# Mixture stage of a four-layer kernel: expert loop written out on every engine, expert weights read in place

## The chip, the cores and the metric

The kernel runs on one core of one Trainium2 chip. The metric is the device time of one execution in microseconds; it is given as the median of the timed runs. A profiled execution gives a trace of each engine: TensorE (PE; its weight loads are PEld), VectorE (DVE), ScalarE (ACT), GpSimd (POOL) and SyncE (SP), which issues the DMAs.

## The reference

1024 tokens of width 256 pass four residual layers. The first three (experts chosen by token id, a feed-forward layer with spline weights, and cross attention) lie before the place of the change. The fourth is a mixture of 16 experts, computed densely, each token weighted by its router:

```python
def _L1_ffn_ref(x, sw1, swg, sw2, rw1, rwg, rw2, Wg, Wdown, Wup, biases):
    E, K = (16, 8)
    ...
    shared = x2 @ sw1.T * _sqrelu(x2 @ swg.T) @ sw2.T
    xl = x2 @ Wdown.T
    probas = jax.nn.sigmoid(x2 @ Wg.T)
    ...
    w_dense = jnp.zeros((T, E), x2.dtype).at[jnp.arange(T)[:, None], idx].add(p)
    acc = jnp.zeros_like(xl)
    for e in range(E):
        ye = xl @ rw1[e].T * _sqrelu(xl @ rwg[e].T) @ rw2[e].T
        acc = acc + w_dense[:, e:e + 1] * ye
    out = shared + acc @ Wup.T
```

The latent width is 64, an expert's hidden width 128.

## The kernel before, in words

Every engine has its own program, and semaphores order them. Matrix products keep float32 precision by splitting operands into a high and a low part.

The mixture stage works on *halves*: half k is 512 tokens (k % 2) of expert k // 2, 32 halves in all. Four buffers of each kind (`sq`, `hp`, `eh`, `el`; u = k % 4) go round, and the engines run ahead of each other by `LEAD` = 3 halves. For one half:

- TensorE, `gates_ups` (L1480): two matmuls into a gate bank and two into an `ups` bank, with weights from `e1s` (L1491, L1492). After that, in `expert_tensor` (L1503), the sum over experts with weights from `e2s` (L1516 with `eh`, L1517 with `el`).
- ScalarE, `expert_scalar` (L825): `rectify` (Relu of the gates into `sq`, L819), the copy of a scaled half into `eh` (recorded at the helper's line L629), `square` (L823). It rectifies half k + 3, copies half k and squares half k + 3, in this order.
- VectorE, `expert_vector` (L1193): `el = hp - eh` of half k (helper line L852), then `hidden` of half k + 3, the product of `sq` with the `ups` bank into `hp` (L1191). The subtraction reads two tensors in SBUF, the product one in SBUF and one in PSUM.
- GpSimd, `scale` (L616): multiplies `hp` by the router's weights `wb` of this expert, in place (L621).
- SyncE, `spread` (L452): broadcasts one row of router weights to all partitions of `wb` (two buffers); for expert e it waits until expert e - 2 is scaled.

So the way of one half is gates and ups (TensorE), `rectify` and `square` (ScalarE), `hidden` (VectorE), `scale` (GpSimd), `eh` (ScalarE), `el` (VectorE), sum (TensorE). TensorE starts the gates of half k + 5 behind the sum of half k, and ScalarE copies `eh` of half k + 2 behind `rectify` of half k + 5.

`expert_halves` (L365) gives the order on each engine: halves 0 to 3 written out, halves 4 to 23 in a hardware loop of five rounds of four halves, halves 24 to 31 written out. In the loop an expert's number is a register's value. The weights of all experts lie in `e1` and `e2`; before each expert VectorE copies its part to one of two staging buffers, `stage_in` into `e1s` (L1131, 256 columns) and `stage_out` into `e2s` (L1138, 128 columns), recorded as CAST. Four of these copies stand ahead of the router's work on VectorE, the other 28 between the halves.

In the last four halves TensorE also computes the shared expert's output, one part before each sum (`shared_out`, L1494).

Of the kernel before, what the change touches and what calls it, by code (L numbers as in the profile page):

```python
# [19 lines left out]
P = 128  # L20
T, D = 1024, 256
# [112 lines left out]
MOE0 = _n  # L134
# [10 lines left out]
def build(nc, x, ident, ctx_t, tok, cpw, table, stacked, upper, wq, bq, wkv, bkv, bv_t, wp, bp,  # L145
# [6 lines left out]
    with es:  # L152
# [10 lines left out]
        def sem(name):  # L163
# [110 lines left out]
        e1s = [place("C", f"e1s{n}", [P, 2, HID], FP32R) for n in range(2)]  # L274
        e2s = [place("C", f"e2s{n}", [P, 2, LAT], FP32R) for n in range(2)]
# [32 lines left out]
            "e1_in", "wrow_out", "wb_in0", "wb_in1", "stage_in", "stage_out", "out_done",  # L308
# [56 lines left out]
        def expert_halves(eng, step):  # L365

            for k in range(4):
                step(k, k // 2, k, True)
            with eng.Fori(1, NE // 2 - 2) as i:
                for u in range(4):
                    step(4 * i + u, 2 * i + u // 2, u, False)
            for k in range(2 * NE - 8, 2 * NE):
                step(k, k // 2, k % 4, False)

        def within(k):

            return not isinstance(k, int) or k < 2 * NE
# [5 lines left out]
        def _(sp):  # L387
# [64 lines left out]
            def spread(e, n, first):  # L452
                if not first:

                    sp.wait_ge(S["scaled"], 2 * (e - 1))
                sp.dma_start(wb[n][:, :], wrow[bass.ds(e, 1), :].broadcast_to((P, T))).then_inc(S[f"wb_in{n}"], 16)
# [13 lines left out]
        def _(pool):  # L470
# [145 lines left out]
            def scale(k, e, u, first):  # L616

                if u % 2 == 0:
                    pool.wait_ge(S[f"wb_in{u // 2}"], 8 * (e - u // 2) + 16)
                pool.wait_ge(S["drained"], drained(MOE0) + 2 * k + 1)  # L620
                pool.tensor_tensor(hp[u], hp[u], half(wb[u // 2][:, :], u % 2), ALU.mult).then_inc(S["scaled"], 1)  # L621

            expert_halves(pool, scale)
# [3 lines left out]
        def _(act):  # L627
# [185 lines left out]
            def rectify(k, u, first):  # L813

                act.wait_ge(S["filled"], MOE0 + 2 * k + 1)
                if not first:

                    act.wait_ge(S["drained"], drained(MOE0) + 2 * (k - 4) + 1)
# [6 lines left out]
            def expert_scalar(k, e, u, first):  # L825
                v, fresh = (u + LEAD) % 4, first and u + LEAD < 4
                if within(k + LEAD):
                    rectify(k + LEAD, v, fresh)
                act.wait_ge(S["scaled"], k + 1)
                if not first:  # L830
# [7 lines left out]
            for k in range(LEAD):  # L838
                rectify(k, k, True)
                square(k, k)  # L840
            expert_halves(act, expert_scalar)
# [6 lines left out]
        def _(dve):  # L848
# [278 lines left out]
            def stage_in(e, n, first):  # L1127
                if not first:

                    dve.wait_ge(S["filled"], MOE0 + 4 * (e - 1))  # L1130
                dve.tensor_copy(e1s[n][:, :, :], plain(e1[:, bass.ds(e, 1), :, :].rearrange("p o a b -> p (o a) b")))\  # L1131
                   .then_inc(S["stage_in"], 1)

            def stage_out(e, n, first):
                if not first:

                    dve.wait_ge(S["expert_sum"], 2 * (e - 1))
                dve.tensor_copy(e2s[n][:, :, :], plain(e2[:, bass.ds(e, 1), :, :].rearrange("p o a b -> p (o a) b")))\  # L1138
                   .then_inc(S["stage_out"], 1)
# [44 lines left out]
            def hidden(k, u, first):  # L1184
# [382 lines left out]
```

## Time and profile before

| what | value |
| --- | --- |
| timed runs, median of 3 | 560.2 us (559.97 to 562.21) |
| profiled execution, span | 557.9 us |
| busy: VectorE, TensorE, ScalarE, GpSimd | 451.8, 393.8, 346.0, 214.9 us |
| mixture's first scaling starts, its last sum ends | 479.90 us, 549.34 us |
| casts into `e1s` and `e2s` | 16 and 16 |

The span goes from the first to the last instruction of the profiled execution; the timed runs lie 2.3 us above it. Times inside the execution count from the span's start. Busy time includes what an instruction waits inside its own record. A record's end is its start plus its duration; records of one engine can overlap by some hundredths of a microsecond.

### The profile page before, as it was taken

Reading aid. Unit: us, or ns where it says so; the run is one execution under the profiler, and the core shown is the slowest. Engines: PE = TensorE matmul, PEld = TensorE weight load, DVE = VectorE, ACT = ScalarE, POOL = GpSimd, SP = SyncE. Lnnn points to the kernel's source line nnn. Section 1 sums busy time; section 2 is a strip of 40 time slices with the busy share of each in tenths; the row PEclk is TensorE's granted clock in tenths of the full one; section 3 lists DMA queues with packets and bytes.
Section 4 is the critical chain, followed back from the end, with each engine's and each line's share of the span. In section 5 each row is a group of like instructions: output and inputs, shape, how many; then the busy total and the mean of one; then the engine's idle time right before and its main releaser. Section 6 shows DMA issues by size and latency. Waiting matters only on the chain.

```text
span 557.9 us, 9708 instructions
## 1 busy us (share of the span) xinstructions
PE 393.8 (71%) x2802; PEld 292.5 (52%) x2828; DVE 451.8 (81%) x649; ACT 346.0 (62%) x574; POOL 214.9 (39%) x313
## 2 busy tenths in 40 slices
PE   1687888878999536766766667767665469776774
PEld 1476777757888532443444444444443468544454
DVE  5799986488734767987998888999997775899995
ACT  4455444612233347787888888888889442877771
POOL 2747732025200329242333333333333700576671
PEclk9989999899999776677677667777777587999999
DMA  8620000000000584789788888888888200433332
GB/s 307 243 75 2 1 1 1 0 2 0 1 1 1 139 155 75 136 156 160 136 157 157 156 152 155 156 157 157 157 156 153 38 1 1 152 116 113 118 108 76
DMA packets 146553, 56.19 MB, mean 101 GB/s; under 512 B 134992, under 2 KB 143056, under 8 KB 145888
## 3 DMA queue, kind: packets, MB, share of 16 engines
q1 hardware_dynamic: 146528, 55.87, 45.0%
q8 instruction: 13, 0.21, 0.1%
q14 instruction: 12, 0.10, 0.1%
HBM read 21.19 MB, written 1.11 MB: 40 GB/s over the span
## 4 chain that ended last, share of the span: by engine, by line
PE 26%; DVE 25%; issue 17%; ACT 15%; DMA 12%; POOL 3%; DVEq 1%; ACTq 1%; SPq 0%; POOLq 0%
DMA pT<-pu 10%; ACT pu L755 7%; DVE smax L1078 6%; PE psum L1234 5%; PE psum L1235 4%; PE psum L1236 4%; DVE pl L852 3%; PE psum L1402 3%; DVE prod L892 3%; PE psum L1365 3%; PE psum L1254 3%; DVE el L852 2%; ACT ph L629 2%; ACT sq L823 2%; POOL smax L360 2%
## 5 line engine op out<-in xcount | busy, mean ns | idle before, releaser
L755 ACT ACTIVATE pu<-psum,smax,qsh 128x1024 uint16<-128x1024 f32 x128 | 154.0, 1213 | 21.0 <-POOL smax L360 15.7
L1078 DVE TENSOR_REDUCE smax<-psum 128x1 f32<-128x1024 f32 x128 | 153.1, 1214 | 8.2 <-PE psum L1402 7.3
L1402 PE MATMUL psum<-kT,qT 128*128 128x512 bf16 x230 | 101.5, 527 | 66.4 <-ACT pu L755 51.5
L360 POOL TENSOR_SCALAR smax<-smax,nqsh 128x1 f32<-128x1 f32 x120 | 46.8, 390 | 130.3 <-DVE smax L1078 130.3
L1387 PEld LDWEIGHTS psum<-vint,pT 128*128 128x128 bf16 x1024 | 56.8, 107 | 63.8 <-issue 35.9
L621 POOL TENSOR_TENSOR hp<-hp,wb 128x512 f32<-128x512 f32 x32 | 46.8, 1483 | 56.2 <-DMA wb<-router_rows 37.2
L1052 DVE CAST pT<-pT 128x2048 bf16<-128x2048 uint16 x64 | 49.4, 772 | 22.5 <-DMA pT<-pu 21.8
L1387 PE MATMUL psum<-vint,pT 128*128 (+1 forms) x1024 | 55.8, 176 | 9.8 <-DVE pT L1052 9.7
L1402 PEld LDWEIGHTS psum<-kT,qT 128*128 128x128 bf16 x256 | 18.2, 110 | 71.9 <-ACT pu L755 55.7
L852 DVE TENSOR_TENSOR pl<-prod,ph 128x512 fp32r<-128x512 f32 x32 | 40.6, 1269 | 15.1 <-ACT ph L629 15.1
L629 ACT ACTIVATE ph<-prod 128x512 fp32r<-128x512 f32 x32 | 20.2, 632 | 43.1 <-DVE prod L892 42.3
L892 DVE TENSOR_TENSOR prod<-gate_s,psum 128x512 f32<-128x512 f32 x34 | 23.1, 679 | 26.0 <-PE psum L1236 17.0
L1254 PE MATMUL psum<-idf,xn 128*128 128x128 f32 x64 | 14.3, 411 | 27.0 <-DVE xn L870 25.4
L672 ACT ACTIVATE gate_s<-psum 128x512 f32<-128x512 f32 x34 | 20.2, 594 | 21.0 <-PE psum L1236 21.0
L629 ACT ACTIVATE qT<-psum 128x512 bf16<-128x512 bf16 x34 | 20.2, 596 | 16.4 <-PE psum L1365 16.4
L498 POOL TENSOR_TENSOR gate_s<-gate_s,mask 128x512 f32<-128x512 f32 x16 | 19.9, 1246 | 26.6 <-ACT gate_s L672 26.6
L819 ACT ACTIVATE sq<-psum 128x512 f32<-128x512 f32 x32 | 18.9, 591 | 15.8 <-PE psum L1492 15.8
L1516 PE MATMUL psum<-eh,e2s 128*128 128x512 f32 x32 | 14.3, 446 | 19.4 <-DVE el L852 19.4
L1254 PEld LDWEIGHTS psum<-idf,xn 128*128 128x128 f32 x64 | 12.4, 218 | 28.2 <-DVE xn L870 16.1
L1491 PE MATMUL psum<-xlh,e1s 128*128 128x512 f32 x64 | 25.8, 403 | 1.8 <-DVE e1s L1131 1.3
L755 ACT ACTIVATION_READ_ACCUMULATOR pu<-psum,smax,qsh 128x1 f32 x128 | 26.8, 209 | 0.0
L1492 PE MATMUL psum<-xll,e1s 128*128 128x512 f32 x64 | 25.2, 394 | 0.0
(217 smaller groups left out, 1063.5 us busy)
## 6 DMA issues: line engine op xcount, KB each, us to landing
wb<-router_rows SPq DMA_DIRECT2D x16, 512.0 KB, 3.6
cps<-in_cpw SPq DMA_DIRECT2D x3, 1024.0 KB, 12.5
X<-in_x SPq DMA_DIRECT2D x2, 512.0 KB, 4.0
craw<-in_ctx_t SPq DMA_DIRECT2D x1, 1024.0 KB, 7.9
tab<-in_table SPq DMA_DIRECT2D x1, 1024.0 KB, 10.4
side<-in_upper SPq DMA_DIRECT2D x1, 1024.0 KB, 14.5
e1raw<-in_rwg_t SPq DMA_DIRECT2D x2, 512.0 KB, 10.5
e1raw<-in_rw_t SPq DMA_DIRECT2D x2, 512.0 KB, 10.0
```

Source lines behind the costliest of these rows:

```text
L360: eng.tensor_scalar(smax[t % 4][:, 1:2], smax[t % 4][:, 0:1], nqsh[n][:, t:t + 1], LOG255, ALU.mult, ALU.add).then_inc(S["maxed"], 1)
L621: pool.tensor_tensor(hp[u], hp[u], half(wb[u // 2][:, :], u % 2), ALU.mult).then_inc(S["scaled"], 1)
L629: act.activation(o, i, ACT.Copy, **k).then_inc(S[name], 1)
L755: act.activation(part(pu, n, t), scores[slot(n, t)], ACT.Exp, bias=smax[t % 4][:, 1:2], scale=qsh[n % 3][:, t:t + 1], accum_out=zsum[n % 3 ...
L852: dve.tensor_tensor(o, plain(a), plain(b), ALU.subtract).then_inc(S[name], k)
L892: dve.tensor_tensor(prod[j % NH][:, :], gate_s[j % NH][:, :], bank[b % RING], ALU.mult).then_inc(S["drained"], 1 + b - n)
L1052: dve.tensor_copy(p[:, :], p[:, :].bitcast(U16)).then_inc(S["pT_ready"], 1)
L1078: dve.reduce_max(smax[t % 4][:, 0:1], scores[slot(n, t)], AX.X).then_inc(S["reduced"], 1)
L1234: pe.matmul(o, lhs[0], rhs[0], start=start, stop=False, skip_group_check=not group)
L1254: mm = pe.transpose(bank[n % RING][:, t * P:(t + 1) * P], src[:, 4 * h + t, k * P:(k + 1) * P], idf[:, :])
L1387: mm = pe.matmul(mixed[:, t * HD:(t + 1) * HD], p[:, c * P:(c + 1) * P], vint[:, c, bass.ds(h * HD, HD)], start=c == 0, stop=c == NT - 1)
L1402: mm = pe.matmul(scores[slot(n, t)][:, b * HALF:(b + 1) * HALF], qT[n % 3][:, t * P:(t + 1) * P], kT[n % 3][:, b * HALF:(b + 1) * HALF], s ...
```

## The change

The staging buffers and their copies go, TensorE reads `e1[:, e, m, :]` and `e2[:, e, :, :]` themselves, and the loop over halves is written out for all 32 halves on TensorE, VectorE, ScalarE and GpSimd, and for the 16 broadcasts on SyncE. Waits on `stage_in` and `stage_out` go; TensorE gets one wait on `e1_low` (GpSimd's part of `e1`) ahead of the first gates. All other waits ask for the same counts as before.

```diff
-        e1s = [place("C", f"e1s{n}", [P, 2, HID], FP32R) for n in range(2)]
-        e2s = [place("C", f"e2s{n}", [P, 2, LAT], FP32R) for n in range(2)]
...
-        def expert_halves(eng, step):
-            for k in range(4):
-                step(k, k // 2, k, True)
-            with eng.Fori(1, NE // 2 - 2) as i:
-                for u in range(4):
-                    step(4 * i + u, 2 * i + u // 2, u, False)
-            for k in range(2 * NE - 8, 2 * NE):
-                step(k, k // 2, k % 4, False)
+        def expert_halves(step):
+            for k in range(2 * NE):
+                step(k, k // 2, k % 4)
...
-            spread(0, 0, True)
-            spread(1, 1, True)
-            with sp.Fori(1, NE // 2) as i:
-                spread(2 * i, 0, False)
-                spread(2 * i + 1, 1, False)
+            for e in range(NE):
+                if e >= 2:
+                    sp.wait_ge(S["scaled"], 2 * (e - 1))
+                sp.dma_start(wb[e % 2][:, :], wrow[e:e + 1, :].broadcast_to((P, T))).then_inc(S[f"wb_in{e % 2}"], 16)
...
-            dve.wait_ge(S["e1_low"], 4)
-            dve.wait_ge(S["moe_low"], 7)
-            for n in range(2):
-                stage_in(n, n, True)
-                stage_out(n, n, True)
...
-            def expert_vector(k, e, u, first):
-                if u % 2 and within(k + 2) and not (first and u == 1):
-                    stage_out(e + 1, 1 - u // 2, False)
+            def expert_vector(k, e, u):
                 dve.wait_ge(S["expert_high"], k + 1)
-                if not first:
+                if k >= 4:
                     dve.wait_ge(S["expert_sum"], k - 3)
                 sub(el[u], hp[u], eh[u], "expert_low")
                 if within(k + LEAD):
-                    hidden(k + LEAD, (u + LEAD) % 4, first and u + LEAD < 4)
-                if u % 2 == 0 and within(k + 6):
-                    stage_in(e + 3, 1 - u // 2, False)
+                    hidden(k + LEAD, (u + LEAD) % 4)
...
-                if u % 2 == 0:
-                    pe.wait_ge(S["stage_in"], e + 1)
...
-                    pe.matmul(o, e1s[u // 2][:, m, :], half(xlh[:, :], u % 2), start=True, stop=False)
-                    pe.matmul(o, e1s[u // 2][:, m, :], half(xll[:, :], u % 2), start=False, stop=True).then_inc(S["filled"], 1)
+                    pe.matmul(o, e1[:, e, m, :], half(xlh[:, :], k % 2), start=True, stop=False)
+                    pe.matmul(o, e1[:, e, m, :], half(xll[:, :], k % 2), start=False, stop=True).then_inc(S["filled"], 1)
...
-                w = e2s[u // 2][:, :, :].rearrange("p a b -> p (a b)")
+                w = e2[:, e, :, :].rearrange("p a b -> p (a b)")
...
+            pe.wait_ge(S["e1_low"], 4)
```

How VectorE's instructions stand in the program: two halves of the loop's body before (`el` and `hp` are the tiles of the text above, numbers behind a name are buffers; REGISTER_ALU and ISA rows compute registers for the waits and addresses).

```order
L852 TENSOR_TENSOR el_201<-hp_193,eh_197 128x512 [waits expert_sum]
L1185 REGISTER_ALU
L1186 ISA [waits squared]
L1191 TENSOR_TENSOR hp_196<-sq_192,psum 128x512 [waits expert_high,expert_low,filled]
L1130 ISA
L1131 ISA [waits filled]
L1131 COPY e1s_176<-e_171 128x256
L1137 REGISTER_ALU
L1138 ISA [waits expert_sum]
L1138 COPY e2s_178<-e_172 128x128
L1196 REGISTER_ALU
L1198 REGISTER_ALU [waits expert_high]
```

And the same place of the changed program (a line of its file stands 17 to 37 lines higher up):

```order
L835 TENSOR_TENSOR el_197<-hp_189,eh_193 128x512 [waits expert_sum,expert_high]
L1154 TENSOR_TENSOR hp_192<-sq_188,psum 128x512 [waits expert_high,filled,expert_low,squared]
L835 TENSOR_TENSOR el_198<-hp_190,eh_194 128x512 [waits expert_sum,expert_high]
L1154 TENSOR_TENSOR hp_189<-sq_185,psum 128x512 [waits expert_high,filled,expert_low,squared]
L835 TENSOR_TENSOR el_199<-hp_191,eh_195 128x512 [waits expert_sum,expert_high]
```

Behind a product into `hp` the next instruction is now the next `el`; before, after every second one, two casts stood there.

GpSimd's scalings in the loop before (`wb_187` and `wb_188` are the two broadcast buffers):

```order
L620 ISA [waits wb_in0]
L621 TENSOR_TENSOR hp_193<-hp_193,wb_187 128x512 [waits drained]
L620 ISA
L621 TENSOR_TENSOR hp_194<-hp_194,wb_187 128x512 [waits drained]
L620 ISA [waits wb_in1]
L621 TENSOR_TENSOR hp_195<-hp_195,wb_188 128x512 [waits drained]
```

And in the changed program:

```order
L604 TENSOR_TENSOR hp_189<-hp_189,wb_183 128x512 [waits drained,wb_in0]
L604 TENSOR_TENSOR hp_190<-hp_190,wb_183 128x512 [waits drained]
L604 TENSOR_TENSOR hp_191<-hp_191,wb_184 128x512 [waits drained,wb_in1]
L604 TENSOR_TENSOR hp_192<-hp_192,wb_184 128x512 [waits drained]
L604 TENSOR_TENSOR hp_189<-hp_189,wb_183 128x512 [waits drained,wb_in0]
```

The scalings keep their order and their waits; only the register instructions between them are gone. TensorE's listing has 1394 rows before and 1475 after, VectorE's 411 and 403, ScalarE's 295 and 324.

## Rows read from the trace of the kernel before

**Rows 1.** The head of the profile page.

```profile
span 557.9 us, 9708 instructions
```

**Rows 2.** Stretches: length; busy PE, PEld, DVE, ACT, POOL; granted clock, DMA share, GB/s.

```profile
460.00:470.00 10.00, 10.00 (x44) 8.50 (x44) 6.56 (x39) 2.46 (x4) 0.00 (x0) 0.66 0.00 0
...
500.00:520.00 20.00, 14.62 (x58) 9.99 (x56) 20.00 (x29) 14.86 (x29) 14.52 (x10) 1.00 0.35 124
```

**Rows 3.** Groups by form, 475 to 545 us: busy us, mean ns, idle before.

```profile
L1138 DVE CAST e2s<-e 128x128 fp32r x10 | 13.0, 1302 | 0.0
...
L1131 DVE CAST e1s<-e 128x256 fp32r x10 | 7.9, 787 | 0.0
```

**Rows 4.** The two casts' lines over the whole execution.

```profile
L1138 DVE CAST e2s<-e x16: 220/1300/1308, 460.5 to 543.8; 128x128 fp32r x10, 128x128 fp32r<-128x128 f32 x6
L1131 DVE CAST e1s<-e x16: 283/786/1208, 460.3 to 535.4; 128x256 fp32r x10, 128x256 fp32r<-128x256 f32 x6
```

**Rows 5.** Timeline of VectorE, one round of the loop: start, duration.

```profile
502.64 0.68 DVE L852 TENSOR_TENSOR el<-hp,eh 128x512 fp32r<-128x512 f32 x1
...
503.84 0.68 DVE L852 TENSOR_TENSOR el<-hp,eh 128x512 fp32r<-128x512 f32 x1
...
505.04 0.79 DVE L1131 CAST e1s<-e 128x256 fp32r x1
505.75 1.30 DVE L1138 CAST e2s<-e 128x128 fp32r x1
506.97 0.68 DVE L852 TENSOR_TENSOR el<-hp,eh 128x512 fp32r<-128x512 f32 x1
```

**Rows 6.** Timeline of GpSimd, same round: first scaling, then both as one row.

```profile
504.00 1.68 POOL L621 TENSOR_TENSOR hp<-hp,wb 128x512 f32<-128x512 f32 x1 [1.36 <-DVE hp L1191]
...
504.00 2.96 POOL L621 TENSOR_TENSOR hp<-hp,wb 128x512 f32<-128x512 f32 x2 [1.36 <-DVE hp L1191]
```

**Rows 7.** Timeline of GpSimd (scalings 1 and 2, 2 and 3) and VectorE, loop's head.

```profile
479.90 2.57 POOL L621 TENSOR_TENSOR hp<-hp,wb 128x512 f32<-128x512 f32 x2 [37.15 <-DMA wb<-router_rows]
...
481.12 3.04 POOL L621 TENSOR_TENSOR hp<-hp,wb 128x512 f32<-128x512 f32 x2
...
481.86 1.15 DVE L852 TENSOR_TENSOR el<-hp,eh 128x512 fp32r<-128x512 f32 x1
```

**Rows 8.** Timeline of TensorE: a sum in the loop, the stage's last two sums.

```profile
503.38 0.50 PE L1516 MATMUL psum<-eh,e2s 128*128 128x512 f32 x1 [1.19 <-DVE el L852]
...
547.57 0.40 PE L1516 MATMUL psum<-eh,e2s 128*128 128x512 f32 x1
...
548.94 0.40 PE L1517 MATMUL psum<-el,e2s 128*128 128x512 f32 x1
```

**Rows 9.** Timeline of ScalarE, same round.

```profile
504.69 0.60 ACT L819 ACTIVATE sq<-psum 128x512 f32<-128x512 f32 x1 [1.08 <-PE psum L1492]
505.19 0.62 ACT L629 ACTIVATE eh<-hp 128x512 fp32r<-128x512 f32 x1
...
506.23 0.59 ACT L819 ACTIVATE sq<-psum 128x512 f32<-128x512 f32 x1
```

**Rows 10.** Timeline of GpSimd and SyncE's queue; landing times of all 16 broadcasts.

```profile
495.34 2.97 POOL L621 TENSOR_TENSOR hp<-hp,wb 128x512 f32<-128x512 f32 x2 [1.36 <-DVE hp L1191]
...
498.48 0.34 SPq L456 DMA_DIRECT2D wb<-router_rows  x1
...
DMA to landing us min/median/max: 3.3/3.6/4.9
```

**Rows 11.** VectorE behind the first casts; GpSimd's last work on `e1`; instruction queue.

```profile
463.13 0.43 DVE L1149 TENSOR_REDUCE prob<-psum 128x128 f32<-128x256 f32 x1 [2.07 <-PE psum L1452]
...
434.90 7.85 POOL L595 TENSOR_TENSOR e<-e1raw,e 64x1024 fp32r<-64x1024 f32 x3
...
q8 instruction: 13, 0.21, 0.1%
```

**Rows 12.** A piece of the chain that ended last: a 512-column matmul before the stage.

```profile
465.83 0.43 PE psum L1234
```

More of the change, by code:

```diff
@@ L823, in square, with expert_scalar @@
                 act.activation(sq[u], sq[u], ACT.Square).then_inc(S["squared"], 1)
-            def expert_scalar(k, e, u, first):
-                v, fresh = (u + LEAD) % 4, first and u + LEAD < 4
+            def expert_scalar(k, e, u):
+                v = (u + LEAD) % 4
                 if within(k + LEAD):
-                    rectify(k + LEAD, v, fresh)
+                    rectify(k + LEAD, v)
                 act.wait_ge(S["scaled"], k + 1)
-                if not first:
+                if k >= 4:
                     act.wait_ge(S["expert_low"], k - 3)
@@ L838, in _ @@
             for k in range(LEAD):
[L839 removed]
+                rectify(k, k)
                 square(k, k)
[L841 removed]
+            expert_halves(expert_scalar)
             for h in range(2):
@@ L1501, in shared_out, with expert_tensor @@
                         both(s2h, s2l, ALL), t == 0, False, group=False)
-            def expert_tensor(k, e, u, first):
-                if within(k + LEAD + 1):
-                    gates_ups(k + LEAD + 1, e + (u % 2 + LEAD + 1) // 2, (u + LEAD + 1) % 4, False)
-                else:
-                    shared_out(k + LEAD + 1 - 2 * NE)
-                if u % 2 == 0:
-                    pe.wait_ge(S["stage_out"], e + 1)
+            def expert_tensor(k, e, u):
+                ahead = k + LEAD + 1
+                if within(ahead):
+                    gates_ups(ahead, ahead // 2, ahead % 4)
+                else:
+                    shared_out(ahead - 2 * NE)
                 pe.wait_ge(S["expert_low"], k + 1)
-                begin = first and u < 2
-                last = not within(k + 2)
-                w = e2s[u // 2][:, :, :].rearrange("p a b -> p (a b)")
-                o = bank[4 + u % 2]
-                pe.matmul(o, w, eh[u], start=begin, stop=False, skip_group_check=True)
-                pe.matmul(o, w, el[u], start=False, stop=last, skip_group_check=True).then_inc(S["expert_sum"], 1)
+                w = e2[:, e, :, :].rearrange("p a b -> p (a b)")
+                o = bank[4 + k % 2]
+                pe.matmul(o, w, eh[u], start=k < 2, stop=False, skip_group_check=True)
+                pe.matmul(o, w, el[u], start=False, stop=not within(k + 2), skip_group_check=True).then_inc(S["expert_sum"], 1)
+            pe.wait_ge(S["e1_low"], 4)
             for k in range(LEAD + 1):
-                gates_ups(k, k // 2, k, True)
-            expert_halves(pe, expert_tensor)
+                gates_ups(k, k // 2, k)
+            expert_halves(expert_tensor)
             pe.wait_ge(S["acc_low"], 2)
```

47 lines of the change are left out of this document (16 added, 31 removed).

## The prediction

> **What bounds the kernel now.** The page first: the span is 557.9 us [rows 1]. The timed runs have a median of 560.2 us, so 2.3 us lie around the span; I sum against the span and take the same difference off the median. About 2.8 us (0.5%) is what a measurement of this kernel can tell from no change.
>
> Then the stretches of the mixture stage. From 500 to 520 us VectorE is busy for all of its 20.00 us, while TensorE, ScalarE and GpSimd show 14.5 to 14.9 us and the granted clock is 1.00, the 2.4 GHz level [rows 2]. So VectorE looks like the bound. But busy is not the same as working, and the groups say so: the cast into `e2s` moves half as many elements as the one into `e1s` and takes 1302 ns against 787 [rows 3]. Line by line, the shortest of the same casts took 220 and 283 ns [rows 4]; these ran ahead of the loop, while GpSimd was idle. In the loop the casts wait for something inside their records.
>
> The timeline shows what. In one expert's round of VectorE [rows 5] and GpSimd beside it [rows 6], with all ends worked out as start plus duration:
> - `el` runs 503.84 to 504.52. GpSimd's first scaling starts at 504.00 by its record and ends at 505.68, 1.16 us after `el`'s end.
> - The cast into `e1s` stands from 505.04 and ends at 505.83, 0.15 us after that scaling. The second scaling ends at 506.96, 1.13 us after this cast's end.
> - The cast into `e2s` stands from 505.75 and ends at 507.05, 0.09 us after the second scaling. The next `el` starts at 506.97.
>
> The two engines never work at once, except beside the product into `hp` (L1191), which has one operand in PSUM. `el` behaves as the casts do: at the head of the loop it starts at 481.86 and ends at 483.01, which is 0.54 us after the second scaling's end (482.47), and the third scaling ends at 484.16, 1.15 us behind it [rows 7]. So the round of 4.33 us (502.64 to 506.97) is the sum of turns at one shared resource, and two of its turns are the casts. Two scalings, each with a cast behind it, are followed by `el`, product, `el`, in which GpSimd stands idle 1.36 us for the product.
>
> **The change part by part.** *Casts.* Thirty-two go, 28 of them between the halves. Their own work in the loop is only 0.15 + 0.09 us per expert. What counts is the place they held: while `e1s` and then `e2s` wait, `el` cannot be reached on VectorE, and GpSimd takes two turns running. Without them VectorE's order is `el`, product, `el`, product. Each `el` then waits for one scaling at most, and each scaling for one `el`: one half costs 1.16 + 0.54 = 1.70 us, one expert 3.40 us.
>
> This holds if `el` is already waiting when a scaling ends. From the end of an `el` (503.32) to TensorE's sum is 0.06 us (503.38) [rows 8]; the gates that follow let ScalarE start `Relu` at 504.69, `eh` at 505.19, done at 505.81 [rows 9]. So the `el` two halves later can stand ready 2.49 us after this one's end. In the new rhythm it gets its turn 2 x 1.70 - 0.54 = 2.86 us after it. Spare: 0.37 us, with no register instruction of the old loop taken off.
>
> *Other engines in the new rhythm.* ScalarE repeats every 1.54 us per half (504.69 to 506.23) [rows 9], under 1.70. TensorE's 14.62 us in 20 [rows 2] become a share of 0.73 x 4.33 / 3.40 = 0.93. Both fit, with little room.
>
> *Broadcasts of `wb`.* A row is fetched when the expert two before is scaled. GpSimd ended a pair at 498.31, SyncE issued at 498.48, and landing takes 3.6 us in the median [rows 10]: 3.77 us. GpSimd now wants it after 2 x 1.70 + 0.54 = 3.94 us. That fits by 0.17 us; the issue may come earlier still, as SyncE's register work goes. Cost taken: nothing; at the longest landing (4.9 us) it is a rival below.
>
> *Things at nothing.* Four of the casts stand ahead of the loop; VectorE waits 2.07 us behind them for the router's matmuls, which hides them before and after [rows 11]. TensorE's new wait on `e1_low` is over long before: GpSimd's last work on `e1` ends near 442.7 [rows 11], before the router is even computed; behind that wait stand all gate matmuls. Reading weights in place changes an address, not the size of a load. The written-out code has to be fetched: the instruction queue moved 13 blocks in the whole kernel [rows 11]. TensorE's listing grows by 81 rows on 1394, a block or two. Lower bound nothing (the straight parts of the kernel run today without a fetch on the chain); upper bound two blocks at 4.9 us, the longest transfer of the stage. I take nothing.
>
> *Sum.* The first scaling starts at 479.90 as before, since it waits for a broadcast [rows 7]. The cast that stood between the first two scalings is gone: the second ends 0.15 us earlier (482.47 - 0.15), at 482.3, and `el` of half 0 at 482.84 (before: 483.01). Half 30 ends its `el` at 482.84 + 30 x 1.70 = 533.84. In the tail TensorE took from half 30's sum (547.57) to the last one's end (549.34) 1.77 us [rows 8]; starting 0.06 us after the `el` this gives 535.7. Against 549.34 that is 13.6 us, rounded down to 13.5: a span of 544.4 and a time of **546.7 us**.
>
> **A rule beside the row.** The rows give 0.54 us for an `el` and 1.16 us for a scaling, each from the other's end [rows 6, 7]. The Trainium skill (SBUF — State Buffer, section SBUF: two separate sides) says why they exclude each other: VectorE and GpSimd share a port pair under an exclusive lock, held for the whole instruction by whichever starts first, and a VectorE instruction with two SBUF inputs takes it against a GpSimd one that reads SBUF. The trace agrees on the exclusion. By a measurement further on in the same section the loser starts about 115 ns after the other's end; if each turn were a full record and such a gap, this change would gain nothing, and 0.54 and 1.16 us, both shorter than the free records, speak against that here.
>
> **The rivals.**
> - *The pairs stay.* The rhythm has a second form: GpSimd a half ahead, two scalings running. Then the next `el` is ready 2.49 us after the last one's end, but the first scaling of the pair ends at 505.68, 2.36 us after it, and the second takes the turn. The round is 2.36 + 1.16 + 0.54 = 4.06 us; saved 0.27 x 15 = 4.1 us, time 556.1. For it: it is what runs today. Against: today it starts from a cast that lets a scaling pass `el` at 484.16, and no cast is left to do so. A delay of over 0.37 us on ScalarE or TensorE would bring it about.
> - *The broadcasts bind.* At 4.9 us of landing each, two experts take 0.17 + 4.9 + 1.16 + 0.54 + 1.16 = 7.93 us: 3.97 each, saved 5.4, time 554.8. For it: the spare is 0.17 us. Against: 4.9 was one extreme, the median is 3.6.
> - *Whole records add up.* If turns do not overlap in the records, a half costs 0.68 + 2.57/2 = 1.97 us: saved 30 x (2.165 - 1.97) = 5.9, time 554.3. Against it stand 0.54 and 1.16. A further gap at each handover of about 0.1 us would take the rest away: no change. By the Trainium skill's 115 ns (the section above) it would be 2.2 us a half, no gain.
> - *No sharing at all.* If the casts alone were at fault, the loop from `el` to `el` binds: 2.49 + 0.68 = 3.17 us an expert, saved 17, time 543. Against: `el` at 481.86 waits in its own record.
> - *TensorE slows.* From 460 to 470 us the granted clock was 0.66 after a stretch in which the engine had waited much and run the router's narrow matmuls [rows 2]; at the 1.2 GHz level a 512-column matmul took 0.43 us [rows 12]. Six a half make 2.58 us against 2.165 now: 30 x 0.42 = 12.5 us lost, time 573. It decides from 0.36 us a matmul. Against: the clock is 1.00 all through this stage, and the engine gets busier, not idler.
>
> **How the numbers follow.** Alternating turns 0.64 (own range 545.5 to 549: turns of 1.13 + 0.54 take 0.9 us off; 0.05 us more at each turn or a few late broadcasts add 2), pairs stay 0.14, broadcasts 0.06, whole records 0.05, no sharing 0.04, no change by gaps 0.04, TensorE slows 0.03. Faster by over 0.5%: 0.64 + 0.14 + 0.06 + 0.05 + 0.04 = 0.93; within 0.04; slower 0.03. The range goes from the lower end of the likeliest, a little under it, to the pairs' time: 544.5 to 556.2; it leaves out no sharing, no change and the slow clock, 0.11, and some of the edges.
>
> **What would show it.** Right: an expert's round of 3.40 us; no casts; `el` records of about 1.15 us, each ending 0.54 us after a scaling's end, one by one; GpSimd without idle time in the stage and its records near 1.70 us; ScalarE above 0.9 busy; the last sum of TensorE near 536. Wrong: rounds of 4.06 us with two scalings running and GpSimd idle behind them (pairs), GpSimd idle for `wb` (broadcasts), `el` of 0.68 us beside a running scaling (no sharing), or a granted clock under 1.00 after 480 us.

## The result and the profile after

The changed kernel takes 547.4 us, the median of four runs (546.16 to 548.59), against 560.1 us for the kernel before, four runs next to it (559.97 to 562.21). The ratio is 0.9761 with a 95% interval of 0.9738 to 0.9785: faster by 12.7 us. The forecast was 546.7 us.

The head of the page of the changed kernel, with the line on instruction fetches:

```profile
span 544.1 us, 9326 instructions
...
PE 398.2 (73%) x2802; PEld 293.0 (54%) x2828; DVE 434.4 (80%) x617; ACT 347.8 (64%) x574; POOL 221.6 (41%) x313
...
q8 instruction: 13, 0.21, 0.2%
```

This execution took 546.16 us, 2.1 us more than its span. The instruction queue moved 13 blocks as before [rows 11]; the written-out code needed no further one.

Its stretches, with the columns of [rows 2]:

```profile
460.00:470.00 10.00, 10.00 (x52) 8.38 (x51) 5.79 (x36) 3.60 (x6) 0.00 (x0) 0.83 0.00 0
500.00:520.00 20.00, 19.21 (x72) 12.24 (x70) 18.51 (x24) 18.90 (x36) 19.03 (x13) 1.00 0.41 146
```

In the stage no engine is busy for the whole 20 us now. TensorE, ScalarE and GpSimd, all under 15 us before, stand at 18.9 to 19.2. The clock of 1.00 is the 2.4 GHz level.

The groups of GpSimd and VectorE, 481 to 537 us (columns as in [rows 3]), show what the busy time is made of:

```profile
L604 POOL TENSOR_TENSOR hp<-hp,wb 128x512 f32<-128x512 f32 x30 | 48.4, 1637 | 3.1 <-DMA wb<-router_rows 3.0
L835 DVE TENSOR_TENSOR el<-hp,eh 128x512 fp32r<-128x512 f32 x31 | 31.4, 1012 | 3.8 <-ACT eh L612 0.2
L1154 DVE TENSOR_TENSOR hp<-sq,psum 128x512 f32<-128x512 f32 x29 | 19.6, 675 | 0.0
```

The casts are gone, and `el` has grown from 0.68 us, its usual record in the loop before [rows 5], to a mean of 1012 ns: it now waits inside its record, once in every half, where before the casts did. The product, with one operand in PSUM, keeps its 675 ns.

The timeline of VectorE, two `el` with a product between them, and after it GpSimd's scalings beside them, where a row with x2 holds two in succession:

```profile
488.37 0.97 DVE L835 TENSOR_TENSOR el<-hp,eh 128x512 fp32r<-128x512 f32 x1
489.27 0.67 DVE L1154 TENSOR_TENSOR hp<-sq,psum 128x512 f32<-128x512 f32 x1
490.07 0.98 DVE L835 TENSOR_TENSOR el<-hp,eh 128x512 fp32r<-128x512 f32 x1
```

```profile
487.49 1.31 POOL L604 TENSOR_TENSOR hp<-hp,wb 128x512 f32<-128x512 f32 x1 [0.40 <-DMA wb<-router_rows]
...
487.49 3.01 POOL L604 TENSOR_TENSOR hp<-hp,wb 128x512 f32<-128x512 f32 x2 [0.40 <-DMA wb<-router_rows]
...
488.76 3.44 POOL L604 TENSOR_TENSOR hp<-hp,wb 128x512 f32<-128x512 f32 x2
```

Start plus duration gives the turns. A scaling ends at 488.80, `el` at 489.34 (0.54 later), the next scaling at 490.50 (1.16 later), the next `el` at 491.05 (0.55), the next scaling at 492.20 (1.15). One by one, 1.70 us a half. The first `el` needed this copy of ScalarE, done at 488.34, 0.46 us ahead of the scaling's end:

```profile
487.71 0.63 ACT L612 ACTIVATE eh<-hp 128x512 fp32r<-128x512 f32 x1
```

The last sum ends at 534.21 us:

```profile
533.82 0.39 PE L1469 MATMUL psum<-el,e 128*128 128x512 f32 x1
```

From the first scaling to there are 534.21 - 477.75 = 56.46 us; before they were 549.34 - 479.90 = 69.44 [rows 7, 8]. So the stage gives 12.98 us. The two spans differ by 13.9 us; the other 0.9 lies outside the stage. The first scaling came 2.15 us earlier, behind a stretch with a granted clock of 0.83 against 0.66 [rows 2], and the output behind the last sum took 9.86 us against 8.60, again with another clock, here first after and then before:

```profile
535.00:544.00 9.00, 4.56 (x24) 0.81 0.35 117
```

```profile
549.00:558.00 9.00, 3.34 (x26) 0.98 0.35 117
```

Over all traces of this study the first scaling starts between 477.75 and 482.18 us, and from the last half's scaling to the end pass 12.7 to 14.7 us (where GpSimd does it), in no order that goes with what was changed. So each kernel below is compared by its time, and by the stretch from the first to the last scaling's start, which the line of the scalings shows. For the changed kernel it is 52.2 us, for the kernel before 64.5:

```profile
L604 POOL TENSOR_TENSOR hp<-hp,wb x32: 1272/1738/1752, 477.8 to 530.0; 128x512 f32<-128x512 f32 x32
its engine sat idle before it (us, times) until:
  DMA wb<-router_rows: 38.5, 10
```

Of the 38.5 us, 35.5 are the wait ahead of the first scaling; nine late broadcasts share the other 3.0. Eight of the nine cost nothing: GpSimd idles for up to 0.43 us there (0.40 in the rows above), and in that time `el` has its turn of 0.54 us anyway. Across these eight, every second scaling starts 3.39 to 3.42 us after the one before. The ninth was late by more than a turn of `el`, and there the distance is 3.71 us, 0.3 us lost:

```profile
504.84 6.42 POOL L604 TENSOR_TENSOR hp<-hp,wb 128x512 f32<-128x512 f32 x4 [0.71 <-DMA wb<-router_rows]
```

### The profile page after: what moved, and what is told of

Same layout as the page of the kernel before. It is cut to its first block, busy times and chain, and to the rows that moved or that the text cites. A ratio compares the mean times of both kernels' runs of the same rounds, so it can differ in the third digit from the quotient of the medians.

```text
span 544.1 us, 9326 instructions
## 1 busy us (share of the span) xinstructions
PE 398.2 (73%) x2802; PEld 293.0 (54%) x2828; DVE 434.4 (80%) x617; ACT 347.8 (64%) x574; POOL 221.6 (41%) x313
## 4 chain that ended last, share of the span: by engine, by line
PE 25%; DVE 23%; DMA 16%; issue 14%; ACT 13%; POOL 8%; SPq 0%; ACTq 0%; DVEq 0%; POOLq 0%
DMA pT<-pu 9%; ACT pu L738 8%; DVE smax L1061 6%; POOL hp L604 5%; PE psum L1191 5%; DMA wb<-router_rows 5%; PE psum L1192 4%; PE psum L1193 4%; DVE pl L835 4%; PE psum L1359 3%; PE psum L1322 3%; DVE prod L875 3%; PE psum L1211 3%; ACT ph L612 2%; DMA toki<-in_tok 2%
## 5 line engine op out<-in xcount | busy, mean ns | idle before, releaser
L1359 PE MATMUL psum<-kT,qT 128*128 128x512 bf16 x230 | 99.7, 519 | 66.6 <-ACT pu L738 52.1
L358 POOL TENSOR_SCALAR smax<-smax,nqsh 128x1 f32<-128x1 f32 x120 | 48.1, 401 | 127.8 <-DVE smax L1061 127.8
L604 POOL TENSOR_TENSOR hp<-hp,wb 128x512 f32<-128x512 f32 x32 | 50.9, 1615 | 38.6 <-DMA wb<-router_rows 38.5
L1344 PE MATMUL psum<-vint,pT 128*128 (+1 forms) x1024 | 57.3, 176 | 9.4 <-DVE pT L1035 8.5
L835 DVE TENSOR_TENSOR el<-hp,eh 128x512 fp32r<-128x512 f32 x32 | 32.4, 1011 | 4.1 <-ACT eh L612 0.4
L1446 PE MATMUL psum<-xlh,e 128*128 128x512 f32 x64 | 25.4, 398 | 0.5 <-DVE prod L875 0.5
L1447 PE MATMUL psum<-xll,e 128*128 128x512 f32 x64 | 25.2, 394 | 0.0
L1193 PE MATMUL psum<-hh,w3l 128*128 128x512 f32 x64 | 25.2, 394 | 0.0
```

Of the source, the lines that this page charges most:

```text
L358: eng.tensor_scalar(smax[t % 4][:, 1:2], smax[t % 4][:, 0:1], nqsh[n][:, t:t + 1], LOG255, ALU.mult, ALU.add).then_inc(S["maxed"], 1)
L604: pool.tensor_tensor(hp[u], hp[u], half(wb[e % 2][:, :], k % 2), ALU.mult).then_inc(S["scaled"], 1)
L835: dve.tensor_tensor(o, plain(a), plain(b), ALU.subtract).then_inc(S[name], k)
L1193: return pe.matmul(o, lhs[1], rhs[0], start=False, stop=stop, skip_group_check=not group)
L1344: mm = pe.matmul(mixed[:, t * HD:(t + 1) * HD], p[:, c * P:(c + 1) * P], vint[:, c, bass.ds(h * HD, HD)], start=c == 0, stop=c == NT - 1)
L1359: mm = pe.matmul(scores[slot(n, t)][:, b * HALF:(b + 1) * HALF], qT[n % 3][:, t * P:(t + 1) * P], kT[n % 3][:, b * HALF:(b + 1) * HALF], s ...
```

## The experiments

Each starts from the changed kernel. "Stage" is the time between the starts of the first and the last scaling, in the profiled execution; an expert's period is the distance from a scaling to the next but one in the steady rhythm (for the changed kernel the mean from the third scaling on; with every fourth half on VectorE half a round of four halves). Each ratio is to the kernel before, run next to it on the same chip.

| kernel | median us | ratio to before, 95% | stage us | expert us |
| --- | --- | --- | --- | --- |
| before | 560.1 | | 64.5 | 4.33 |
| changed | 547.4 | 0.9738 to 0.9785 | 52.2 | 3.43 (mean) |
| both casts back | 559.8 | 0.9972 to 1.0015 | 64.6 | 4.33 |
| casts into `e1s` only | 558.4 | 0.9940 to 0.9972 | 62.9 | 4.20 |
| casts into `e2s` only | 557.3 | 0.9927 to 0.9963 | 61.5 | 4.15 |
| copies from PSUM | 547.2 | 0.9741 to 0.9804 | 52.2 | as changed |
| copies from SBUF | 558.2 | 0.9951 to 0.9990 | 63.9 | 4.21 |
| scaling of 16 columns | 540.5 | 0.9606 to 0.9686 | 46.8 | 3.13 |
| `el` of 16 columns | 545.1 | 0.9695 to 0.9770 | 50.7 | irregular |
| every fourth half on VectorE | 552.7 | 0.9835 to 0.9885 | | 3.83 |
| three buffers for `wb` | 555.8 | see below | 61.6 | 4.15 |
| three buffers, idle time filled | 546.4 | 0.9723 to 0.9759 | 51.8 | 3.40 |
| one extra matmul | 548.5 | 0.9760 to 0.9879 | 52.2 | as changed |
| four extra matmuls | 548.9 | 0.9754 to 0.9808 | 53.9 | 4.15 for two |

**Both casts back, loop written out.** The staging buffers and casts return at their old places:

```diff
+                if k % 2 and k > 1 and within(k + 2):
+                    stage_out(e + 1)
                 dve.wait_ge(S["expert_high"], k + 1)
...
                     hidden(k + LEAD, (u + LEAD) % 4)
+                if k % 2 == 0 and within(k + 6):
+                    stage_in(e + 3)
...
-                    pe.matmul(o, e1[:, e, m, :], half(xlh[:, :], k % 2), start=True, stop=False)
+                    pe.matmul(o, e1s[e % 2][:, m, :], half(xlh[:, :], k % 2), start=True, stop=False)
```

> The changed kernel with all 32 casts back: the loop stays written out on every engine, TensorE takes its weights from the staging buffers again. Theory (the casts' places in the order of turns cost the time, the written-out loop is worth nothing): a round of 4.2 to 4.35 us, scalings again in running pairs, GpSimd idle about 1.3 us behind each pair, time 558 to 561 us. Rival (the gain comes from the loop being written out, without register and branch instructions): round 3.43 us, time 546 to 549 us. In between would mean that both have a part.

Measured: 559.76 us, no difference from before. GpSimd's timeline, two successive rounds:

```profile
502.27 2.91 POOL L606 TENSOR_TENSOR hp<-hp,wb 128x512 f32<-128x512 f32 x2 [1.43 <-DVE hp L1174]
506.60 2.91 POOL L606 TENSOR_TENSOR hp<-hp,wb 128x512 f32<-128x512 f32 x2 [1.43 <-DVE hp L1174]
```

The round is 4.33 us again, a running pair and an idle stretch, as in [rows 6]. Writing out the loop is worth nothing by itself; the whole gain comes with the casts and the waits on them.

**One cast alone.** The casts into `e1s` come back without those into `e2s`, and the other way round.

> The changed kernel with only the 256-column casts into e1s back (16 of them, 12 behind a product in even halves); the sum's weights are read in place. Theory (turns): a single cast behind the product lets GpSimd take a second scaling before the next el; after it el, product, el run with GpSimd idle for the product, and an expert costs 0.54 + 1.16 + 0.15 + 1.13 + 0.5 + 0.68 = 4.16 us against 3.43: nearly the whole loss is back, 555.5 to 558.5 us. Rival A (each cast costs its own work): 0.15 us an expert, 549 to 550 us. Rival B (the loss is shared between the two casts by the time that their records stand, 0.79 against 1.30 us): 0.38 of 12.7 us, near 552 us.

> The changed kernel with only the 128-column casts into e2s back (behind the product of even halves, ahead of the el of odd ones); the gates' weights are read in place. Theory (turns): the same as with the other cast alone, since it stands at the same place, 0.06 us an expert cheaper: 4.10 us, 555 to 558 us. Both single casts together would then be worth some 19 us apart and only 12.7 us at once. Rival A (own work): 0.09 us an expert, 548.5 to 549.5 us. Rival B (shared by the records): 0.62 of 12.7 us, near 555 us.

Measured: 558.42 and 557.25 us. GpSimd with the casts into `e1s`, and then with those into `e2s`:

```profile
501.60 2.91 POOL L605 TENSOR_TENSOR hp<-hp,wb 128x512 f32<-128x512 f32 x2 [1.29 <-DVE hp L1166]
505.80 2.91 POOL L605 TENSOR_TENSOR hp<-hp,wb 128x512 f32<-128x512 f32 x2 [1.29 <-DVE hp L1166]
```

```profile
500.37 2.86 POOL L605 TENSOR_TENSOR hp<-hp,wb 128x512 f32<-128x512 f32 x2 [1.29 <-DVE hp L1166]
504.52 2.86 POOL L605 TENSOR_TENSOR hp<-hp,wb 128x512 f32<-128x512 f32 x2 [1.29 <-DVE hp L1166]
```

The rounds are 4.20 and 4.15 us, expected 4.16 and 4.10. Taken alone, either kind of cast costs 10 to 11 of the 12.7 us, though one copies half as many columns as the other. By these times, removing one of the two from the old kernel would have brought 2.3 or 3.4 us (560.7 for before on that chip); only removing both changes the rhythm.

Why one cast costs nearly as much as two stands in the rows beside the first of the scalings with casts into `e2s`:

```profile
500.37 1.62 POOL L605 TENSOR_TENSOR hp<-hp,wb 128x512 f32<-128x512 f32 x1 [1.29 <-DVE hp L1166]
501.35 0.72 DVE L1114 CAST e2s<-e 128x128 fp32r<-128x128 f32 x1
501.41 0.62 ACT L613 ACTIVATE eh<-hp 128x512 fp32r<-128x512 f32 x1
```

The scaling ends at 501.99 and the cast at 502.07, but `eh` too ends only at 502.03: the next `el`, which needs it, comes too late for its turn with or without the cast. In the steady rhythm of both kernels `eh` ends 0.03 to 0.06 us behind the first scaling of each pair. Once the pairs run they go on by themselves; below, a kernel without any cast does the same with the same 4.15 us. So a cast is needed to bring the pairs about, not to keep them. Beyond that, the casts into `e1s` cost some 0.05 us an expert and those into `e2s` nothing that these rows show.

**A copy that shares nothing, and one that does.** VectorE makes 15 copies (the expectations say 16) of 256 columns into a tile that nobody reads, at the same place with the same waits, once from the product's PSUM bank and once from `e1` in SBUF:

```diff
                 if within(k + LEAD):
+                    if k % 2 == 0:
+                        dve.wait_ge(S["filled"], MOE0 + 2 * (k + LEAD) + 2)
...
+                        dve.tensor_copy(spare[e % 2][:, :], ups[(u + LEAD) % 4][:, 0:2 * HID]).then_inc(S["dummy"], 1)
                     hidden(k + LEAD, (u + LEAD) % 4)
```

> The changed kernel plus 16 copies of 256 columns on VectorE, one ahead of the product in each even half, from the product's own bank in PSUM to a spare tile that nobody reads. Theory (turns): no operand pair that excludes GpSimd, and its 0.3 to 0.4 us fit beside the running scaling (1.16 us, of which the product takes 0.68): 546.5 to 549 us. Rival (VectorE's busy time binds): 16 times 0.35, 551 to 554 us. A second way to be wrong: the copy makes el miss its turn, then near 556 us.

> As the copies from PSUM, same place, same size and same waits, but the 256 columns come from e1 in SBUF. Theory (turns): the copy waits for the running scaling's end; the product behind it then runs with GpSimd idle, and the next el goes ahead of the next scaling: an expert costs about 0.54 + 1.16 + 0.15 + 0.68 + 0.68 + 1.16 = 4.37 us against 3.43, time 557 to 562 us. Rival (VectorE's busy time, own work): the same or less than from PSUM, since the copy's own work was 0.28 us ahead of the loop: 547 to 553 us.

Measured: 547.22 and 558.24 us. The copies' lines, from PSUM and from SBUF:

```profile
L1167 DVE COPY spare<-psum x15: 409/411/411, 481.6 to 529.5; 128x256 f32<-128x256 f32 x15
```

```profile
L1167 DVE COPY spare<-e x15: 1373/1382/1386, 482.8 to 541.7; 128x256 f32<-128x256 f32 x15
```

The same 256 columns cost nothing from PSUM and 11 us from SBUF, where the record is 0.97 us longer: the copy waits for the running scaling, and the product behind it runs with GpSimd idle. This is the plainest evidence that VectorE's busy time is not the bound. The Trainium skill (SBUF — State Buffer, section SBUF: two separate sides) names the resource: copies between SBUF tensors can enter a mode that takes the port pair shared with GpSimd. The runs agree on which operations exclude each other; they don't show the port.

**The two partners of the exclusion made small.** GpSimd scales 16 of 512 columns of each half (the scaling of the others is left out); and, in another kernel, `el` is formed for 16 columns from half 4 on (the low part of the others is left out):

```diff
-                pool.tensor_tensor(hp[u], hp[u], half(wb[e % 2][:, :], k % 2), ALU.mult).then_inc(S["scaled"], 1)
+                pool.tensor_tensor(hp[u][:, 0:16], hp[u][:, 0:16], half(wb[e % 2][:, :], k % 2)[:, 0:16], ALU.mult).then_inc(S["scaled"], 1)
```

```diff
-                sub(el[u], hp[u], eh[u], "expert_low")
+                n = HALF if k < 4 else 16
+                sub(el[u][:, 0:n], hp[u][:, 0:n], eh[u][:, 0:n], "expert_low")
```

> The changed kernel with GpSimd scaling only 16 of each half's 512 columns; the scaling of the other columns is left out. Theory: turns shrink to some 0.6 + 0.1 us, and what binds next is the way from el over sum, gates, Relu and eh to the el two halves later, 3.17 us, with ScalarE's 1.54 us a half close by: 1.585 us a half against 1.714, 31 times 0.13 = 4 us less, 543 to 544.5 us; el's records fall to 0.68 us. Rival (TensorE or another engine binds already, not the turns): 546.5 to 548 us. Rival (VectorE and GpSimd hardly matter beyond each other: next bound far away): under 541 us.

> The changed kernel with the subtraction el cut to 16 of 512 columns from half 4 on; the low part of the other columns is left out (old values stay). GpSimd scales all columns. Theory (turns): el's turn shrinks from 0.54 to about 0.1 us, a half would cost 1.25 us by turns, and the way from el to el or ScalarE binds: 1.5 to 1.6 us a half, 541 to 544.5 us; GpSimd's records, 1.74 us now, fall to 1.2 to 1.3 us, the same as its turn. Rival (a scaling simply takes 1.6 to 1.7 us, GpSimd is the bound with 0.95 busy): records stay at 1.6 or more, 546.5 to 548 us.

Measured: 540.49 and 545.08 us. With small scalings, the stretch from 500 to 520 us (columns as in [rows 2]):

```profile
500.00:520.00 20.00, 20.00 (x78) 13.37 (x77) 16.68 (x26) 20.00 (x39) 2.62 (x12) 1.00 0.44 161
```

The time lies in the range of the second rival (under 541 us), but its next bound far away is not what the rows show: ScalarE is busy without a gap, and a half takes 3.13 / 2 = 1.565 us, near ScalarE's own 1.54 [rows 9]. I had put 1.585 us, for the way from `el` to `el`: 0.6 us too much over the stage. The kernel came out 3 us faster than expected; the stage lost 5.4 us instead of 4 (1.1 of them at the first three distances, for which the estimate had nothing), and the other 1.5 us lie outside it. With a small `el`, GpSimd's scalings:

```profile
L604 POOL TENSOR_TENSOR hp<-hp,wb x32: 1260/1297/1745, 478.8 to 529.4; 128x512 f32<-128x512 f32 x32
its engine sat idle before it (us, times) until:
  DMA wb<-router_rows: 44.2, 10
```

The median record falls from 1738 to 1297 ns. So a quarter of GpSimd's busy time in the changed kernel is waiting for `el`, and its 19.03 us in 20 don't make it the bound. The time missed its range by 0.6 us because the next limit came sooner than I put it: GpSimd waits 8.2 us for broadcasts between 490 and 530 us, against 3.0 in the changed kernel's whole stage. At this pace the prediction's rival of the broadcasts does bind.

**Every fourth half scaled on VectorE.** This relieves GpSimd of a quarter of its work:

```diff
+                    if on_vector(k + LEAD):
+                        j, v = k + LEAD, (u + LEAD) % 4
...
+                        dve.tensor_tensor(hp[v], hp[v], half(wb[j // 2 % 2][:, :], j % 2), ALU.mult).then_inc(S["scaled_v"], 1)
```

> The changed kernel with every fourth half scaled on VectorE, behind its product, and not on GpSimd (8 of 32 scalings move; one operand pair in SBUF as el, so about 0.68 us). GpSimd shows 0.95 busy in the stage. Theory (turns): behind the moved scaling GpSimd has nothing ready while the next product runs, el goes first, and four halves cost 3 x 1.16 + 2 x 0.54 + 0.68 x 3 + 0.54 = 7.14 us against 6.86: slower by 2 us, 548 to 551 us. Rival A (GpSimd is the bound, a quarter of its work gone): the way from el to el binds, 543 to 544.5 us. Rival B (turns, but the order rearranges itself so that every product stays beside a scaling): 6.2 to 6.34 us for four halves, 543 to 545 us.

Measured: 552.7 us, slower than the changed kernel by 5.3. GpSimd's round of four halves goes from 493.37 to 501.02:

```profile
493.37 2.86 POOL L614 TENSOR_TENSOR hp<-hp,wb 128x512 f32<-128x512 f32 x2 [1.89 <-DVE hp L1165]
497.52 1.61 POOL L614 TENSOR_TENSOR hp<-hp,wb 128x512 f32<-128x512 f32 x1 [1.29 <-DVE hp L1165]
501.02 2.85 POOL L614 TENSOR_TENSOR hp<-hp,wb 128x512 f32<-128x512 f32 x2 [1.89 <-DVE hp L1165]
```

The sign was right and the size too small: 7.65 us, not 7.14. GpSimd idles 1.29 + 1.89 us, each time for a product. The moved scaling has two tensors in SBUF and takes a turn itself (its record has a median of 1003 ns, against 0.68 us expected); and with a half missing GpSimd has nothing to scale while VectorE makes the next product.

**A third buffer for `wb`.** A row is fetched when the expert three before is scaled; the third buffer lies on raw weights that are no longer read.

```diff
-                if e >= 2:
+                if e == 2:
+                    sp.wait_ge(S["e1_low"], 4)
+                if e >= 3:
-                    sp.wait_ge(S["scaled"], 2 * (e - 1))
+                    sp.wait_ge(S["scaled"], 2 * (e - 2))
```

> The changed kernel with a third broadcast buffer for the router's weights (on the raw e1 weights, free by then), so that a row is fetched when the expert three before is scaled. In the changed kernel's trace nine scalings waited for a late broadcast, 3.0 us of GpSimd's time in all. Theory (turns bind, and such a wait is partly taken back because VectorE gets its turn early): 0.014 us a half above 1.70 comes back, 0.3 to 1 us: 546.4 to 547.2 us, not told apart from no change with ease. Rival (the broadcasts bind): all 3.0 us come back, 544 to 545 us.

Measured: six executions of 545.40, 548.52, 555.71, 555.86, 557.24 and 557.74 us. These are two groups, and the longer one lies in no range of the expectation. Only the execution of 557.24 was profiled; the rhythm of the other five is inferred from their times. GpSimd in the profiled one:

```profile
497.70 2.86 POOL L606 TENSOR_TENSOR hp<-hp,e1raw 128x512 f32<-128x512 f32 x2 [1.29 <-DVE hp L1156]
501.86 2.86 POOL L606 TENSOR_TENSOR hp<-hp,wb 128x512 f32<-128x512 f32 x2 [1.29 <-DVE hp L1156]
```

No cast is in this program, and yet the scalings run in pairs, 4.16 us from one to the next: the prediction's rival "the pairs stay" (4.06 us, 556.1 us), reached by another road. The long stage is not one of a lower clock: from 490 to 540 us the granted clock is 1.00 (columns as in [rows 2]).

```profile
490.00:540.00 50.00, 36.81 (x149) 26.39 (x148) 42.39 (x49) 38.37 (x73) 34.49 (x25) 1.00 0.33 111
```

The road begins ahead of that, at TensorE, whose rows at the head of the stage are these:

```profile
482.35 0.50 PE L1470 MATMUL psum<-eh,e 128*128 128x512 f32 x1 [1.93 <-DVE el L837]
...
485.07 0.63 PE L1448 MATMUL psum<-xlh,e 128*128 128x512 f32 x1
```

and its granted clock ahead of them and from there on:

```profile
480.00:483.00 3.00, 1.07 (x5) 1.00 0.35 139
483.00:487.00 4.00, 4.00 (x12) 0.58 0.48 186
```

TensorE had stood idle for 1.93 us ahead of the first sum, for the first `el`. From 483.6 us on matmuls took 0.63 us for 0.39, the 1.2 GHz level, until 486.8. ScalarE's `eh` came late, and VectorE's next `el` could not stand in line in time:

```profile
487.32 1.33 DVE L837 TENSOR_TENSOR el<-hp,eh 128x512 fp32r<-128x512 f32 x1 [1.02 <-ACT eh L614]
```

GpSimd's scaling had ended at 486.85 and the following one took the turn; this `el` ends at 488.65, behind it. From there each expert repeats the pair to the end of the stage, and `eh` ends 0.03 to 0.05 us behind the first scaling of every following pair, as with the casts into `e2s`.

**The same with TensorE's idle time filled.** Seven matmuls into the first sum's bank, overwritten by that sum:

```diff
+                for _ in range(7 if k == 0 else 0):
+                    pe.matmul(bank[4], e1[:, 0, 0, :], half(xlh[:, :], 0), start=True, stop=True)
                 pe.wait_ge(S["expert_low"], k + 1)
```

> The kernel with three broadcast buffers, and seven extra matmuls of 512 columns (1.6 us) on TensorE in the idle time ahead of the first sum, into that sum's bank, overwritten by it. In the profiled run with three buffers TensorE sat idle for 1.93 us there, the granted clock went to the 1.2 GHz level from 483.6 to 486.8 us, and the scalings ran in pairs from then on. Theory (the lower clock delays TensorE once and this sets off the pairs): without the idle time the clock stays at 1.00, the turns alternate to the end, and no run stands at 555: all within 544.5 to 548.5 us. Rival (the third buffer itself brings the pairs, because no late broadcast gives el a free turn any more): most runs at 555 to 557 us again, with a clock of 1.00.

Measured: 546.38 us, five executions from 545.94 to 547.07, none near 555. TensorE's rows there, and after them the stage (columns as in [rows 2]):

```profile
480.75 1.80 PE L1468 MATMUL psum<-xlh,e 128*128 128x512 f32 x7
482.76 0.50 PE L1472 MATMUL psum<-eh,e 128*128 128x512 f32 x1 [0.21 <-DVE el L837]
```

```profile
480.00:530.00 50.00, 48.70 (x181) 31.15 (x180) 45.38 (x58) 47.81 (x89) 50.00 (x31) 1.00 0.42 148
```

GpSimd is busy for all of 50 us, all 29 distances between scalings from the third on are 1.69 to 1.71 us: the predicted rhythm without a flaw. The stage is 0.38 us shorter than in the changed kernel. That fits the one late broadcast that cost 0.3 us there. By their times (0.9723 to 0.9759 and 0.9738 to 0.9785 of before) the two can't be told apart; this one is the lowest median of a kernel that leaves nothing out. The third buffer by itself does not bring the pairs, since it is here too. That the lower clock brought them in the other kernel is argued from one trace of each; the seven matmuls may act in another way than by the clock.

**A delay put in by hand.** The changed kernel with one, or four, extra gate matmuls ahead of those of half 13:

```diff
+                    for _ in range(4 if m == 0 and k == 13 else 0):
+                        pe.matmul(o, e1[:, e, m, :], half(xlh[:, :], k % 2), start=True, stop=True)
                     pe.matmul(o, e1[:, e, m, :], half(xlh[:, :], k % 2), start=True, stop=False)
```

> The changed kernel with one extra gate matmul of 512 columns (0.23 us at the 2.4 GHz level) ahead of the gates of half 13, into the same bank, overwritten by the true ones. Theory (el must stand ready when a scaling ends, spare 0.37 us): absorbed, the turns go on alternating, first to last scaling 52.2 to 52.8 us, time 546.5 to 548.5 us. Rival (the rhythm has no spare): pairs of scalings running from half 10 on, 4.15 us an expert, time 552 to 555 us.

> The changed kernel with four extra gate matmuls (0.93 us) ahead of the gates of half 13, and nothing else. Theory (two rhythms): Relu, eh and el of halves 13, 10 and 10 come some 0.6 us too late for el's turn, a second scaling goes ahead of el, and nothing takes the pairs back: 4.15 us an expert against 3.43 for the remaining 9 to 10 experts, first to last scaling 58 to 60 us, time 553 to 555 us from 0.93 us of work. Rival A (the delay is paid once): 548 to 548.5 us. Rival B (the pairs come but dissolve after some experts): 549 to 552 us.

Measured: 548.46 us with one (546.47, 547.68, 549.24 and 555.85) and 548.90 with four (547.15 to 549.63). In the trace with one, the stage is 52.2 us as without it; the execution of 555.85 was not profiled, and what happened in it stays open. The extra 0.23 us of one matmul were absorbed. With four (0.93 us), the expectation of pairs to the end was wrong by 5 us; the course was that of the rival of pairs that dissolve, at a slightly lower time. GpSimd's rows, and the `el` that ended the pairs:

```profile
500.04 2.92 POOL L604 TENSOR_TENSOR hp<-hp,wb 128x512 f32<-128x512 f32 x2 [1.22 <-DVE hp L1154]
504.18 1.67 POOL L604 TENSOR_TENSOR hp<-hp,wb 128x512 f32<-128x512 f32 x1 [1.23 <-DVE hp L1154]
506.15 3.33 POOL L604 TENSOR_TENSOR hp<-hp,wb 128x512 f32<-128x512 f32 x2 [0.29 <-DMA wb<-router_rows]
...
505.94 0.69 DVE L835 TENSOR_TENSOR el<-hp,eh 128x512 fp32r<-128x512 f32 x1 [0.63 <-ACT eh L612]
```

The pairs did come, with 4.14 us from one to the next. Two experts later a broadcast was late by 0.29 us, `el` found GpSimd idle at 505.94 and took its turn, and the halves alternated again. The stage lost 1.6 us (53.87 against 52.23). With two buffers a late broadcast thus repaired the rhythm, in the one execution that was profiled; with three none is late, and the pairs of the profiled run with three buffers lasted for 13 experts.

## Why the prediction was right, and where it was off

- **The bound.** It said that casts, `el` and scalings take turns, and that VectorE's full 20 us were mostly waiting. Shown: copies from PSUM cost nothing, the same from SBUF 11 us.
- **What the casts cost.** It put their own work at 0.24 us an expert and the loss on the place they hold. Shown by each kind alone: 10 to 11 us each, though the place that they hold is needed only to bring the pairs about, not to keep them.
- **The size of a turn.** The forecast was 1.16 + 0.54 = 1.70 us a half; the rows give 1.16 + 0.54 and 1.15 + 0.55, and the run with three buffers (idle time filled) holds 1.70 for 29 distances. The page's 115 ns at each handover (the Trainium skill, the section named above), by which nothing would have been gained, do not appear: `el` ends 0.54 us behind a scaling, less than the 0.68 of its free record. The Trainium skill's section measured them for a DMA whose descriptors GpSimd writes behind a VectorE copy, which is another case than two alternating instructions. The sign "`el` records of about 1.15 us" was off: they are 0.97 us, since each starts some 0.42 us before the scaling's end.
- **The spare.** `el` was to stand ready 0.37 us ahead of its turn. It needs `eh`, which ends 0.46 us ahead in the rows above; over the stage of the changed kernel, and of the one with three buffers and idle time filled, it is 0.43 to 0.47 us in nearly every half. So the spare was there and a little larger than forecast. Between the two delays put in by hand, 0.23 us left the rhythm and 0.93 us broke it. That a late `el` loses its turn is shown twice, with four matmuls and with three buffers.
- **The broadcasts at nothing.** Nearly right. Nine came late by GpSimd's records, 3.0 us in all, but eight of them inside a turn of `el`, as the prediction's 3.94 us allowed. One exceeded it and cost 0.3 us.
- **The sum.** From the first scaling to the last sum's end 535.7 - 479.9 = 55.8 us were forecast, 56.5 measured: `el` of half 0 ended 3.07 us behind the first scaling's start (2.94 forecast), the next 30 halves took 51.44 us (51.0), the rest 1.95 us (1.83). That the profiled span met 544.4 with 544.1 was luck: the first scaling came 2.15 us early, the stage took 0.7 us more than forecast and the output behind it 1.3 us more than before. The median, 0.7 us above the forecast, is the fairer check.
- **Written-out code and weights in place at nothing.** Shown for the loop by the casts' return in it: 559.8 against 560.7 us of before on that chip, inside the interval. The weights read in place are not the gain by themselves: the kernel with copies from SBUF reads them in place too, at 558.2 us.
- **The pairs.** A rival of 0.14. None of the four runs of the changed kernel stood near its 556.1 us. But the rhythm exists without casts, with 4.15 us an expert against 4.06 forecast, and what brought it about with four extra matmuls is what the prediction named, a delay on TensorE. The prediction took the two rhythms as one case or the other; the same program can go from one to the other within a stage.

## What to carry to other kernels

An engine that shows 100% busy in a stage may be waiting inside its records: compare the same instruction where its partner is idle (0.28 us against 0.79) before calling it the bound, and test with an equal copy that doesn't share the resource. Where two engines take turns, a small instruction can cost far more than its length by making a neighbour miss its turn, and two of them don't add up: here either kind of cast cost nearly all that both did, because either brings the slower rhythm. Such a rhythm can go on without what brought it; look at what sends it there (here a delay on TensorE of 0.93 us) and what brings it back (here a late broadcast), and time a kernel several times before trusting one run.

## What was not expected of the hardware

- One program, two groups of times: 545.4 and 548.5 us, or 555.7 to 557.7, with three broadcast buffers. The profiled one of the longer group ran in pairs for 13 experts.
- TensorE's clock at the head of the stage. In twelve of the fourteen traces TensorE idled 0.21 to 1.77 us ahead of the first sum, and the granted clock stayed at 1.00; after 1.93 us (three buffers) and 2.29 us (every fourth half on VectorE) it went to the 1.2 GHz level 1.0 to 1.3 us after work had begun again, for some 3 us. In the second of these kernels this may have added to its loss; it was not separated.
- A 256-column copy on VectorE took 0.41 us from PSUM and 1.38 us from SBUF at the same place, beside the same scaling.
